# A new order of work in the sum stage, the front and the end of layer 0's FFN, and the causal mask of layer 1 added in PSUM

## What was changed

Sum stage: ScalarE makes the bf16 copy of the next tile and evacuates this tile's transposes before it makes the f32 copy that waits for a store; VectorE quantizes a w_down chunk in parts of four operations per tile; chunk c's transposes come six tiles after its first part. Front: the four weight conversions of a step are split two and two, and the row sums of coming tiles move ahead of them. FFN end: the last two normalized tiles get buffers of their own and their transposes move behind projection units 1 and 3, the loads of three weights of layer 1 are issued after all loads of the FFN, and the memsets for attention go to GpSimd. Layer 1: the mask is -1e6 above the diagonal, added by a matmul with the identity into the scores' PSUM.

```diff
 def a_act(e):
     e.wait_ge(ln_sc, 2)
+    a_xb_act(e, 0)
     for j in range(NT):
-        e.wait_ge(a_xin[j % 2], slot(j))
-        if j >= 2:
-            e.wait_ge(a_tr, j - 1)
-        e.activation(a_xb[j % 2], a_x[j % 2], AF.Identity, ...)
+        a_xb_act(e, j + 1)
+        for c in d_at(j):
+            d_tr_act(e, c)
+        a_xT_act(e, j)
         if j >= 2:
             e.wait_ge(a_st[j % 2], slot(j - 2))
         e.activation(a_so[j % 2], a_x[j % 2], AF.Identity, ...).then_inc(a_t, 1)
-        for c in d_at(j - 1):
-            d_tr_act(e, c)
-        if j >= 1:
-            a_xT_act(e, j - 1)
-    a_xT_act(e, NT - 1)
 def a_dve(e):
+    side_dve(e, 22)
+    side_dve(e, 23)
     for j in range(NT):
-        for c in d_at(j):
-            side_dve(e, 22 + c)
+        for c, a, b in d_steps(j):
+            side_dve(e, 22 + c, a, b)
-D_AT = ((0, 0), (1, 0), (2, 0), (3, 5), (4, 10), (5, 15), (6, 20), (7, 25))
+D_PER, D_LAG = 4, 6
+D_FIRST = {c: 5 * (c - 2) for c in range(2, EC)}
 def d_at(j):
-    return [c for c, j0 in D_AT if j0 == j]
+    return [0, 1] if j == 0 else [c for c, j0 in D_FIRST.items() if j0 + D_LAG == j]
+def d_steps(j):
+    return [(c, D_PER * (j - j0), min(D_PER * (j - j0 + 1), 18))
+            for c, j0 in D_FIRST.items() if 0 <= j - j0 < 5]
 # front, ScalarE, step k
-            cv_out_act(e, k)
+            if k < NP:
+                cv_out_act(e, k, 0, 2)
+            cv_sum_act(e, k + 1)
+            if k + 2 < NP:
+                ln_sum_act(e, k + 2)
             if k + 1 < NP:
                 ln_xn_act(e, k + 1)
...
-            cv_sum_act(e, k + 1)
-            if k + 2 < NP:
-                ln_sum_act(e, k + 2)
+            cv_out_act(e, k, 2 if k < NP else 0, 4)
 # FFN end
+def n_buf(d):
+    return f_xT[d - (NT - 2)] if d >= NT - 2 else n_xb
-            if j == NT + 1:
-                for k in range(1, 4):
-                    l1w_sp(e, k)
 f_sp(e)
+for k in range(1, 4):
+    l1w_sp(e, k)
-for C, u in FIRST_UNITS:
+for i, (C, u) in enumerate(FIRST_UNITS):
     u_pe(e, C, u)
+    if i in (1, 3):
+        ft_pe(e, ("n", NT - 2 + i // 2, 0))
 # layer 1: S_pe, O_pe; mask_dve is gone
             mm = e.matmul(ps_s[t % 2][:, off:off + w], kt[z][:, 128 * jb:128 * jb + 128],
-                          qt[z][:, q0:q0 + w], start=True, stop=True)
+                          qt[z][:, q0:q0 + w], start=True, stop=not stride)
+            if stride:
+                mm = e.matmul(ps_s[t % 2][:, off:off + 128], identb, trineg, start=False, stop=True)
-        if stride:
-            e.wait_ge(h_D, masks)
-        else:
-            e.wait_ge(h_E, t + 1)
+        e.wait_ge(h_E, t + 1)
```

More of the change, by code:

```diff
@@ L151, in build @@
     identb_d = ein("identb", 128, 128, BF16)
-    tri01_d = ein("tri01", 128, 128, BF16)
+    trineg_d = ein("trineg", 128, 128, BF16)
     out_d = nc.dram_tensor("out", [T, D], F32, kind="ExternalOutput").ap()
@@ L173, in build @@
     ln_r2, ln_nb2 = sbuf("ln_r2", 128, NT, F32), sbuf("ln_nb2", 128, NT, F32)
-    tri01 = sbuf("tri01_sb", 128, 128, BF16)
+    trineg = sbuf("trineg_sb", 128, 128, BF16)
     gain_bc = sbuf("gain_bc", 128, 1, F32)
@@ L415, in side_sp, with side_dve @@
             e.dma_start(out=x, in_=src).then_inc(w4_in[k % 4], 16)
-    def side_dve(e, i):
+    def side_dve(e, i, a=0, b=18):
         chunks = SIDES[i]
@@ L425, in side_dve @@
             for h, job in enumerate(jobs):
+                if not a <= 2 * s + h < b:
+                    continue
                 if h < len(chunks):
@@ L539, in setup_sp @@
         e.dma_start(out=identb, in_=identb_d).then_inc(const_in, 16)
-        e.dma_start(out=tri01, in_=tri01_d).then_inc(const_in, 16)
+        e.dma_start(out=trineg, in_=trineg_d).then_inc(const_in, 16)
         e.dma_start(out=gsb, in_=gain).then_inc(const_in, 16)
@@ L675, in cv_fac_dve, with cv_out_act @@
         factor_dve(e, slice(18 + 2 * k, 20 + 2 * k), cv_fac)
-    def cv_out_act(e, k):
+    def cv_out_act(e, k, a, b):
         if k < 7:
             e.wait_ge(cv_fac, k + 2)
-        for n in cv_of(k):
+        for n in cv_of(k)[a:b]:
             if n < 8:
@@ L695, in cv_out_act, with cv_pool @@
                          AF.Sign if (n - 16) // 8 == 3 else AF.Copy).then_inc(cv_w, 1)
-    def cv_pool(e, k):
-        for n in cv_of(k):
+    def cv_pool(e, k, a, b):
+        for n in cv_of(k)[a:b]:
             if n < 16:
@@ L859, in p0_dve @@
             j = 2 * k - 2
+            if k == NP:
+                sm_first_dve(e)
             if k + 1 < NP:
@@ L981, in p0_pool @@
                                 in_=xqT_sb[t % 2]).then_inc(xq_st[t % 2], 16)
-            cv_pool(e, k)
+            cv_pool(e, k, 0, 2)
             if k in SIDE_AT:
                 side_pool(e, SIDE_AT[k])
+            cv_pool(e, k, 2, 4)
     def sm_ev_act(e, bl):
@@ L1000, in sm_act, with sm_first_dve @@
         e.activation(sm_sc, sm_sc, AF.Exp).then_inc(sm_exp, 1)
-    def sm_dve(e):
+    def sm_first_dve(e):
         e.wait_ge(q_o, QX[NP - 1] + 2)
@@ L1007, in sm_dve @@
             e.tensor_scalar(a, b, RS2, None, ALU.mult).then_inc(ln_sc, 1)
+    def sm_dve(e):
         e.wait_ge(sm_ev, 8)
@@ L1071, in a_sp @@
         side_sp(e, 23)
-        for c, j in D_AT[0:3]:
-            side_sp(e, 24 + c)
+        side_sp(e, 24)
+        side_sp(e, 25)
         for j in range(2, NT):
-            for c, j0 in D_AT[3:6]:
-                if j == j0 + 3:
-                    side_sp(e, 24 + c)
             a_load_sp(e, j)
+            for c, j0 in D_FIRST.items():
+                if c >= 4 and j == D_FIRST[c - 2] + 9:
+                    side_sp(e, 22 + c)
             if j in (4, 8):
@@ L1124, in a_xT_act, with a_xb_act @@
         e.activation(a_xT[j % 2], pb_at[j % 2], AF.Copy).then_inc(a_xTd, 1)
+    def a_xb_act(e, j):
+        if j >= NT:
+            return
+        e.wait_ge(a_xin[j % 2], slot(j))
+        if j >= 2:
+            e.wait_ge(a_tr, j - 1)
+        e.activation(a_xb[j % 2], a_x[j % 2], AF.Identity, bias=ln_nb[:, j:j + 1],
+                     scale=ln_r[:, j:j + 1]).then_inc(a_xbd, 1)
     def a_act(e):
         e.wait_ge(ln_sc, 2)
+        a_xb_act(e, 0)
         for j in range(NT):
-            e.wait_ge(a_xin[j % 2], slot(j))
-            if j >= 2:
-                e.wait_ge(a_tr, j - 1)
-            e.activation(a_xb[j % 2], a_x[j % 2], AF.Identity, bias=ln_nb[:, j:j + 1],
-                         scale=ln_r[:, j:j + 1]).then_inc(a_xbd, 1)
+            a_xb_act(e, j + 1)
+            for c in d_at(j):
+                d_tr_act(e, c)
+            a_xT_act(e, j)
             if j >= 2:
@@ L1201, in ft_item @@
             return "h", j - 2, si
-        if si == 5 and 0 <= j - DLAG - 1 < NT:
+        if si == 5 and 0 <= j - DLAG - 1 < NT - 2:
             return "n", j - DLAG - 1, 0
@@ L1210, in build, with ft_pe @@
                 FTN[ft_item(j, si)] = len(FTN)
-    def ft_pe(e, j, si):
-        item = ft_item(j, si)
+    for d in (NT - 2, NT - 1):
+        FTN["n", d, 0] = len(FTN)
+    def ft_pe(e, item):
         if not item:
@@ L1223, in ft_pe @@
         if kind == "n":
-            mm = blocks_pe(e, pb_tr[n % 2], n_xb, EC)
+            mm = blocks_pe(e, pb_tr[n % 2], n_buf(d), EC)
         else:
@@ L1227, in ft_pe, with ft_act @@
         mm.then_inc(ft_ps, 1)
-    def ft_act(e, j, si):
-        item = ft_item(j, si)
+    def ft_act(e, item):
         if not item:
@@ L1235, in ft_act @@
         if kind == "n":
-            e.activation(n_xb, pb_tr[n % 2], AF.Copy).then_inc(ft_ev, 1)
+            e.activation(n_buf(d), pb_tr[n % 2], AF.Copy).then_inc(ft_ev, 1)
             return
@@ L1269, in f_pe @@
                     mm.then_inc(y_ps, 1)
-                ft_pe(e, j, si)
+                ft_pe(e, ft_item(j, si))
                 d, half = j - DLAG, si // 3
@@ L1301, in n_sum_act @@
         e.wait_ge(d_x1, 2 * d + 2)
-        if d >= 1:
+        if 1 <= d < NT - 2:
             e.wait_ge(n_st, 16 * d)
-        e.activation(n_xb, f_g, AF.Identity, accum_out=ln_s[:, d:d + 1]).then_inc(*acs.up())
+        e.activation(n_buf(d), f_g, AF.Identity, accum_out=ln_s[:, d:d + 1]).then_inc(*acs.up())
         e.wait_ge(*acs.at())
-        e.activation(n_xb, f_g, AF.Square, accum_out=ln_q[:, d:d + 1]).then_inc(n_sum, 1)
+        e.activation(n_buf(d), f_g, AF.Square, accum_out=ln_q[:, d:d + 1]).then_inc(n_sum, 1)
     def n_var_dve(e, d):
@@ L1339, in n_xn_act @@
         e.wait_ge(n_rs, d + 1)
-        e.activation(n_xb, f_g, AF.Identity, bias=ln_nb[:, d:d + 1],
+        e.activation(n_buf(d), f_g, AF.Identity, bias=ln_nb[:, d:d + 1],
                      scale=ln_r[:, d:d + 1]).then_inc(n_xn, 1)
@@ L1364, in f_act @@
                     f_down_act(e, j - DLAG, 0)
-                ft_act(e, j, si)
+                ft_act(e, ft_item(j, si))
+                if (j, si) == (NT + DLAG, 2):
+                    ft_act(e, ("n", NT - 2, 0))
+        ft_act(e, ("n", NT - 1, 0))
     def f_job(j, h):
@@ L1400, in f_dve @@
```

(32 more changed lines are left out.)

## What the kernel has to compute

```python
# layer 0
xn = _layernorm(x)
q, k, v = mp_linear(xn, w_q), mp_linear(xn, w_k), mp_linear(xn, w_v)   # rows of w normalized
attn = softmax(einsum('bnsh,bnsk->bnhk', norm(q), norm(k) / sqrt(S)))
s = (xn * 0.5 + mp_linear(einsum('bnhk,bnsk->bnsh', attn, v), w_o) * 0.5) / sqrt(0.5)
h = silu(fp4(xn) @ fp4(w_gate).T) * (fp4(xn) @ fp4(w_up).T)
x = x + s * silu(fp4(h) @ fp4(w_down).T)
# layer 1
xn = _layernorm(x)
scores = where(k_pos > q_pos, -inf, q @ k.T / 8)                        # causal
s = (softmax(scores) @ v) @ Wo.T + bo
x = x + s * silu(xn @ sign(weight).T)
```

## The kernel as it stood

| | |
|---|---|
| median of 3 runs | 3749.44 us (3749.0 to 3751.2) |
| profiled execution, its own time / span | 3750.31 us / 3748.8 us |
| span, slowest and fastest core | 3748.8 and 3727.0 us |
| busy: PE, VectorE, ScalarE | 75%, 58%, 50% |
| sum stage, first and last matmul start | 917.5 and 1441.6 us |
| four tiles of it, start of the matmuls | 1148.93, 1162.55, 1193.51, 1207.04 us |
| PE busy and granted clock, 1030 to 1130, 1130 to 1340 | 42% at 0.63, 45% at 0.61 |
| the same, 1400 to 2420 | 95% at 0.98 |
| the same, 2800 to 3500 | 90% at 0.97 |
| VectorE and ScalarE busy, 2800 to 3500 | 43%, 75% |
| PE at the FFN's end | 2466.5 to 2473.6 idle, 2477.6 to 2493.4 idle, projections from 2494.3 |

### One profiled run, no edit

One profiled execution on the slowest core, in us unless ns is written; L12 is line 12 of the kernel. 1 busy time (PEld: TensorE's weight loads), 2 busy tenths in 40 slices (PEclk: granted clock), 3 DMA queues, 4 the chain that ended last, 5 costly groups with the idle time before them and its releaser, 6 DMA issues.

```text
span 3748.8 us, 47372 instructions; the slowest of 8 cores (3727.0 to 3748.8 us)
## 1 busy us (share of the span) xinstructions
PE 2817.5 (75%) x14270; PEld 1338.7 (36%) x14270; DVE 2164.2 (58%) x3220; ACT 1887.8 (50%) x2549; POOL 277.1 (7%) x480
## 2 busy tenths in 40 slices
PE   3266555457344447999999999969989999788886
PEld 2133323223111113444444444434434444333332
DVE  6699979863222223777777777843433344354434
ACT  5477666654122221344444444431047777688885
POOL 0000000100000000000000000012211111000000
PEclk9977777777666668999999999979999999899999
DMA  6332444332422222022222222264333332388764
GB/s 197 114 122 97 146 151 135 129 126 92 168 98 85 70 71 111 27 69 69 69 70 69 69 70 69 74 206 114 94 88 94 79 79 76 81 208 208 177 157 148
DMA packets 255676, 410.17 MB, mean 109 GB/s; under 512 B 158012, under 2 KB 160060, under 8 KB 254022
## 3 DMA queue, kind: packets, MB, share of 16 engines
q1 hardware_dynamic: 210630, 253.49, 23.9%
q0 software_dynamic: 42688, 145.26, 10.8%
q10 hardware_dynamic: 2112, 8.39, 0.7%
HBM read 261.71 MB, written 145.23 MB: 109 GB/s over the span
## 4 chain that ended last, share of the span: by engine, by line
PE 55%; issue 16%; ACT 12%; DVE 9%; DMA 6%; POOL 0%; ACTq 0%; DVEq 0%; SPq 0%; POOLq 0%
PE ps_u L1259 7%; PE ps_o L1266 7%; PE ps_s L1281 6%; PE ps_s L1627 6%; PE ps_s L1114 5%; PE ps_u L1459 5%; PE ps_u L1471 5%; PE ps_o L1641 5%; ACT mem L1652 3%; DMA s_tm<-mem 3%; DVE mem L379 2%; PE ps_u L1736 2%; PE ps_u L921 2%; PE ps_s L474 2%; ACT mem L504 1%
## 5 line engine op out<-in xcount | busy, mean ns | idle before, releaser
L1652 ACT ACTIVATE mem<-ps_s 128x1024 bf16<-128x1024 f32 (+2 forms) x640 | 548.6, 894 | 199.9 <-PE ps_s L1627 192.4
L1627 PE MATMUL ps_s<-mem 65*128 65x512 bf16 (+3 forms) x1280 | 351.3, 356 | 79.9 <-ACT mem L1652 73.7
L474 PE MATMUL ps_s<-identb_sb,mem 128*128 128x128 bf16 x2016 | 184.2, 249 | 289.2 <-ACT mem L504 114.4
L1641 PE MATMUL ps_o<-mem 128*128 128x512 bf16 (+3 forms) x1280 | 350.9, 356 | 27.4 <-DVE mem L1659 26.2
L1114 PE MATMUL ps_s<-mem 128*128 128x512 bf16 x512 | 197.4, 570 | 205.3 <-ACT mem L1124 205.3
L1281 PE MATMUL ps_s<-mem 128*128 128x512 bf16 x1408 | 341.2, 385 | 0.0
L1259 PE MATMUL ps_u<-mem 128*128 128x512 bf16 (+1 forms) x1536 | 337.8, 363 | 4.4 <-DMA mem<-xqT 4.4
L1266 PE MATMUL ps_o<-mem 128*128 128x512 bf16 (+1 forms) x1536 | 336.4, 362 | 0.0
L1354 ACT ACTIVATE mem<-ps_u 128x512 f32<-128x512 f32 x192 | 107.8, 562 | 380.4 <-PE ps_u L1259 238.7
L474 PEld LDWEIGHTS ps_s<-identb_sb,mem 128*128 128x128 bf16 x2016 | 153.0, 112 | 341.5 <-issue 321.3
L1150 DVE TENSOR_TENSOR mem<-mem,ps_s 128x1024 f32<-128x1024 f32 x32 | 39.1, 1222 | 403.1 <-PE ps_s L1114 403.1
(11 more groups left out here) (183 smaller groups left out, 4092.4 us busy)
## 6 DMA issues: line engine op xcount, KB each, us to landing
mem<-x_in SPq DMA_DIRECT2D x64, 512.0 KB, 4.0
mem<-x_in SPq DMA_DIRECT2D x16, 1024.0 KB, 5.2
s_tm<-mem POOLq DMA_DIRECT2D x32, 512.0 KB, 2.9
mem<-s_tm SPq DMA_DIRECT2D x32, 512.0 KB, 5.4
x<-mem POOLq DMA_DIRECT2D x32, 512.0 KB, 7.1
g<-mem POOLq DMA_DIRECT2D x32, 512.0 KB, 3.0
mem<-x SPq DMA_DIRECT2D x32, 512.0 KB, 6.1
out<-mem POOLq DMA_DIRECT2D x32, 512.0 KB, 5.3
```

What stands on the lines that cost most here:

```text
L474: mm = e.transpose(ps[:, 128 * b:128 * b + 128], x[:, 128 * b:128 * b + 128], identb)
L1627: mm = e.matmul(ps_s[t % 2][:, off:off + w], kt[z][:, 128 * jb:128 * jb + 128], qt[z][:, q0:q0 + w], start=True, stop=True)
L1641: mm = e.matmul(ps_o[m4 % 2][:, q0 - 512 * q4:q0 - 512 * q4 + w], vt[z][:, 128 * jb:128 * jb + 128], PT[t % 3][:, off:off + w], start=(jb ...
L1652: e.activation(PT[t % 3][:, 0:tot], ps_s[t % 2][:, 0:tot], AF.Exp, scale=0.125).then_inc(h_E, 1)
```

## Measured

Faster: a run takes 7.1% less time than it did.

The changed kernel takes 3483.55 us (median of four executions, 3482.88 to 3485.16) against 3750.04 us before (four, 3749.0 to 3751.2): a ratio of 0.929, 95% interval 0.9274 to 0.9306. The profiled execution took 3482.88 us with a span of 3481.3 us on its slowest core.

A forecast was written before the change was run, and what follows sets the result against it. It took no engine as full in the sum stage, where a loop per tile through a store sets the pace; 3749 - 200 - 15 - 30 - 15 + 20 = 3509, so 3510 us was predicted, range 3450 to 3590.

The forecast's parts named there:

- The sum stage loses 215 us: Sum stage: 200 us less with the store out of the tile loop, and a start about 15 us sooner.
- 200 in the loop: Sum stage: 32 tiles make 255 us, some 70 us come on top; against 525 us that is 200 less.
- 15 by an earlier start: Sum stage: starts about 15 us sooner, as VectorE no longer owes a third chunk.
- 8 us per tile: Sum stage loop: f32 copy 1.24, load 4.0, bf16 copy 1.23, evacuation 1.0, with hops about 8 us.
- The 70 us put on top of the tiles: Sum stage: six chunks' transposes and evacuations, VectorE's densest parts and two big weight loads add some 70 us.
- the intervals of 31 us: Sum stage before the change: a whole w_down chunk on VectorE stretches the 13.6 us loop to 31 us, six times.
- In the front 30 us less: Front: the split hides weight-store waits of 5 to 9 us; VectorE allows about 4 us in each of eight steps.
- At the FFN's end 15 us less: FFN's end: the 23 us of PE idling shrink by about 15 us.
- Attention 20 us slower: Layer 1 attention: identity matmuls cost 40 to 60 us, at most 26 us of mask waits go; 20 us more.
- 0.08 us or more: Layer 1: length of each of 512 identity matmuls of 128 columns, 40 to 60 us on PE, busy 90%.
- the 26 us of waits for the mask: Layer 1: at most 26 us of waits for the mask go.

## Afterwards

### Why the prediction was right, and where its terms were wrong

The forecast was 3510 us within 3450 to 3590; 3483.55 us was measured. The main cause of the gain is ScalarE's order in the sum stage, as forecast: it took the store of a tile out of the loop that paces the tiles. With only that order put back, the stage took 459.3 us instead of 306.8 and the kernel 3634.4 us. Order and chunks were also tried one without the other (medians over the cores):

| sum stage, us | w_down chunk in one go | chunk in parts |
|---|---|---|
| f32 copy first | 548.9 (the kernel before) | 459.3 |
| evacuation first | 315.8 | 306.8 (the changed kernel) |

The order is worth 152 us (right column), and cutting up the chunks 9 us (lower row): once the store is out of the loop, a chunk that holds VectorE for 18 us hides in two PSUM buffers. The remaining 90 us, between the upper cells, were not taken apart, for the kernel before differs from the other three in more than the chunks: it transposes three of them ahead of the first tile's matmuls instead of two, has another order of some loads, and has the transposes of each later chunk in PE's queue for the same tile before which VectorE quantizes it, instead of six tiles later. The last is the most likely cause. In the kernel before PE stands 99.9 us in six waits until VectorE has finished a chunk, five of them of 18.9 to 19.3 us in the loop, and in the other three kernels this wait is absent. No run moved the transposes alone.

The Trainium skill, Perfetto Trace Analysis, "Optimizing Scalar/DVE Operations", says that breaking up instructions of ScalarE or VectorE may let work finish sooner where they leave gaps on other engines without being full. The only measurement of that alone here is the 9 us in the new order; what it would give in the old order no run shows.

- *The sum stage loses 215 us (200 in the loop, 15 by an earlier start).* From the stage's first matmul on it lost 231 us (527.2 to 295.7), and that matmul came 10 us sooner, so together it was 27 short. The mechanism of the loop was right. It was put at 8 us per tile: f32 copy, reload of x, bf16 copy, evacuation. The trace has 6.8 to 7.7 us for undisturbed tiles (matmuls from 1136.24 to 1165.61 us, four intervals in 29.4 us, 7.3 on average), which on 32 tiles is 20 us less than forecast. That the reload is in the loop is shown: with half of each load left out the stage lost 20 us. The length of PE's matmuls did not set the pace there: a tile with matmuls of 5.0 us and one with 3.6 us were both followed after about 7.5 us. The 70 us put on top of the tiles came to an estimated 62 (295.7 less 32 times 7.3). One reading was incomplete: the intervals of 31 us, five in the loop of the kernel before, were put down to a whole chunk on VectorE. In each of them PE waits 18.9 to 19.3 us to begin that chunk's transposes, which stand ahead of the tile's matmuls; a whole chunk without its transposes there cost little in the new order.
- *In the front 30 us less.* 21 were measured, as the sum of two larger effects of which one was missed, so that the sum came near the forecast by luck. The front takes two tiles per step. In the traces of the slowest cores seven late steps went from 39.6 to 44.0 us to 36.4 to 36.7, 5 us each where 4 were forecast, and ScalarE's waits for the weight stores from 63 us in sum to 8; that the split of the conversions did this was not run by itself. But the early steps grew from 37 to 40 us to 42 to 44, and the first of them began 8 us later, since the change also moved the sums over w_v and w_o ahead of the normalization, where ScalarE waits for their loads. With only those sums put back late, the front took 762.5 us instead of 805.5 and the kernel 3443.9 us in the faster of two executions. So the rest of the front's change is worth 64 us, and the moved sums took 43 of it back. The forecast read only the stores that leave, not what the moved instructions wait for themselves.
- *At the FFN's end 15 us less.* 5 were measured. PE's waits for the normalized tiles went, but PE waits in the new place, 11.9 us, for VectorE, which waits for the first stores of q. Moving the memsets that stand ahead of these stores in GpSimd's queue behind them changed the stretch by 1 us, so they are not the main reason; what sets those stores' landing stays open.
- *Attention 20 us slower.* It came out even (-0.6), and both terms were mis-sized. The 512 identity matmuls were put at 0.08 us or more. A neighbour starts 0.06 us after one at a granted clock of 0.98 (3000.88 to 3000.94 us), so an estimate for all is 31 us. And the 26 us of waits for the mask were taken for the mask's own, though 11.3 of them were one wait behind four memsets between the sequences, which the change moved to GpSimd as well. With the mask alone put back on VectorE the kernel took 3474.0 us: the mask by matmul costs 10 us, and by the traces the memsets moved off VectorE give it back.

The Trainium skill, TensorE: Matmul & The Clock Gate, "Back-to-back issue gap", gives about 81 ns for 128-column matmuls in a stream with weight loads and about 56 ns for an isolated gap. The 0.06 us here, between wide matmuls, is nearer to the second.

### What to carry to other kernels

Where a stage has no full engine, write down the loop that paces one tile and look for a wait on something that went out, such as a store of two tiles earlier, placed in an in-order queue ahead of what the next engine needs: taking that wait out of ScalarE's way was worth 152 us here. Look for the same on PE: transposes that stood in its queue too early for the VectorE work that feeds them held it for 99.9 us in the kernel before. Ask of every instruction that is moved forward what it waits for itself, since it holds up all that follows on its engine (43 us in the front). And look at the longest single wait of a group before putting a price on it: 11.3 of 26 us belonged to four unrelated memsets ahead in the queue.

### What the runs showed of the hardware that was not expected

- A memset of one partition took as long as one of 128 partitions: 1.76 us on VectorE for 2048 bf16 columns either way, and 1.80 to 1.82 us on GpSimd.
- Halving the 512 KB loads of x in the sum stage took them from 4.0 to 4.2 us to 3.1 to 3.6, not to half.
- A 128-column matmul with weights of its own delayed its neighbour by 0.06 us at a granted clock of 0.98, though its weight load is listed with 0.10 us.
